# A transformer block with routed experts: a fixed region of rows per expert, batch 0 dispatched ahead of batch 1, six weight sets and own row buffers for the expert tiles

**Trace summary.** The page is one execution under the profiler, slowest core; times in us unless marked ns, Lnnn a source line. Parts: engine busy times, 40 slices in busy tenths (PEclk is TensorE's granted clock), DMA queues, the critical chain, the costliest instruction groups (busy, mean ns, idle before and its releaser), DMA issues.

```text
span 903.1 us, 16620 instructions
## 1 busy us (share of the span) xinstructions
PE 702.7 (78%) x4325; PEld 619.2 (69%) x4325; DVE 622.8 (69%) x1632; ACT 553.8 (61%) x1304; POOL 324.9 (36%) x384
## 2 busy tenths in 40 slices
PE   3828999999999999999999999936821565664640
PEld 2626888888888888888888888834621555654630
DVE  5516888888988888888888888886810433343437
ACT  2316887887888878888788887827410433342322
POOL 1307853333324434334333342343175122222141
PEclk9978999999999999999999999977965888787675
DMA  7796543534544355354353444200132354545434
GB/s 263 256 281 107 130 116 79 130 93 93 116 106 103 93 116 127 65 134 104 81 128 93 99 110 114 73 1 1 67 129 74 110 167 151 173 156 176 164 94 122
DMA packets 88671, 108.29 MB, mean 120 GB/s; under 512 B 47840, under 2 KB 68576, under 8 KB 86208
## 3 DMA queue, kind: packets, MB, share of 16 engines
q1 hardware_dynamic: 74048, 99.13, 41.2%
q10 hardware_dynamic: 12096, 3.65, 2.6%
q0 software_dynamic: 2496, 5.15, 1.6%
HBM read 48.32 MB, written 26.03 MB: 82 GB/s over the span
## 4 chain that ended last, share of the span: by engine, by line
PE 64%; DMA 11%; issue 9%; DVE 7%; POOL 3%; ACT 2%; SPq 2%; ACTq 2%; DVEq 0%; POOLq 0%
PE out_ps L1377 15%; PE score_ps L1344 15%; PE trans_ps L1359 14%; PE shared_ps L1391 6%; DMA k_hl<-split_scratch 3%; DMA y_scratch<-normed_rows,wqk 2%; PE shared_ps L1260 2%; PE score_ps L1260 2%; PE shared_ps L1261 2%; PE shared_ps L1262 2%; DMA q_hl<-split_scratch 2%; ACTq L752 2%; POOL y_scratch L678 1%; PE score_ps L1262 1%; PE score_ps L1261 1%
## 5 line engine op out<-in xcount | busy, mean ns | idle before, releaser
L761 ACT ACTIVATE probs<-score_ps,row_min 128x128 f32<-128x128 f32 (+7 forms) x256 | 190.1, 743 | 65.8 <-DVE row_min L1001 51.5
L1014 DVE TENSOR_TENSOR pT_lo<-trans_ps,pT_hi 128x512 fp32r<-128x512 f32 (+3 forms) x384 | 201.6, 552 | 17.9 <-ACT pT_hi L782 17.8
L782 ACT ACTIVATE pT_hi<-trans_ps 128x512 fp32r<-128x512 f32 (+3 forms) x384 | 185.4, 492 | 43.6 <-PE trans_ps L1359 31.8
L1001 DVE CUSTOM_DVE_ANT_0 score_ps<-score_ps,bias 128x128 f32<-128x128 f32 (+7 forms) x256 | 194.6, 760 | 24.7 <-PE score_ps L1344 21.3
L1359 PE MATMUL trans_ps<-ident,probs 128*128 128x128 f32 x1152 | 191.2, 275 | 2.3 <-DVE pT_lo L1014 1.9
L1344 PE MATMUL score_ps<-k_hl,q_hl 128*128 128x512 f32 (+2 forms) x768 | 184.0, 353 | 5.0 <-DMA k_hl<-k_hl 3.8
L579 POOL TENSOR_TENSOR acc<-acc,head_out 128x512 f32<-128x512 f32 x64 | 82.8, 1293 | 213.6 <-DVE head_out L1032 213.5
L1377 PE MATMUL out_ps<-pT_hi,v_hl 128*128 128x512 f32 (+2 forms) x384 | 156.7, 409 | 1.1 <-DVE pT_lo L1014 1.1
L1359 PEld LDWEIGHTS trans_ps<-ident,probs 128*128 128x128 f32 x1152 | 137.9, 141 | 26.5 <-DVE pT_lo L1014 11.9
L1344 PEld LDWEIGHTS score_ps<-k_hl,q_hl 128*128 128x128 f32 x768 | 135.7, 190 | 25.6 <-DMA k_hl<-k_hl 4.0
L1377 PE MATMUL out_ps<-pT_lo,v_hl 128*128 128x512 f32 (+2 forms) x384 | 133.3, 347 | 0.0
(11 more groups left out here) (183 smaller groups left out, 1197.9 us busy)
## 6 DMA issues: line engine op xcount, KB each, us to landing
q_hl<-k_hl SPq DMA_DIRECT2D x64, 256.0 KB, 3.7
k_hl<-k_hl SPq DMA_DIRECT2D x32, 512.0 KB, 4.3
k_hl<-split_scratch SPq DMA_DIRECT2D x32, 512.0 KB
v_scratch<-probs SPq DMA_DIRECT2D x16, 512.0 KB, 4.1
v_raw<-v_scratch SPq DMA_DIRECT2D x32, 256.0 KB, 4.6
split_scratch<-normed_rows SPq DMA_DIRECT2D x16, 512.0 KB, 5.6
q_hl<-split_scratch SPq DMA_DIRECT2D x14, 512.0 KB
normed_rows<-in_W_halves SPq DMA_DIRECT2D x16, 256.0 KB, 5.9
```

The costliest lines, as they stand in the source:

```text
L761: act.activation(probs[s % 4][:, 0:n], scores_of(s % QB)[:, 0:n], ACT.Exp, bias=row_min[:, s:s + 1], scale=-1.0, accum_out=row_sum[:, s:s ...
L782: act.activation(pT_hi[c][:, CH * g:CH * g + m, q * P:(q + 1) * P], trans_ps[k % 2][:, 0:m * P].rearrange("p (m q) -> p m q", q=P), ACT.Co ...
L1001: dve.tensor_tensor_reduce(out=ps, in0=ps, in1=bias_b[b][:, T - n:T], scale=1.0, scalar=3e38, op0=ALU.add, op1=ALU.min, accum_out=row_min[ ...
L1014: dve.tensor_tensor(pT_lo[c][dst], trans_ps[k % 2][:, 0:m * P].rearrange("p (m q) -> p m q", q=P), pT_hi[c][dst], ALU.subtract).then_inc(p ...
```

**Old kernel.**

| | before |
|---|---|
| median of 3 runs | 909.73 us |
| profiled execution, its own time | 905.23 us |
| span of its profile | 903.1 us |
| granted TensorE clock, mean over the span | 0.897 |
| TensorE busy | 702.7 us (78%) |
| VectorE busy | 622.8 us (69%) |
| ScalarE busy | 553.8 us (61%) |
| GpSimd busy | 324.9 us (36%) |

**Reference program.**

```python
def attention(x, Wq, Wk, Wv, Wo, bo, rel_pos_bias):
    q, k, v = heads(x @ Wq), heads(x @ Wk), heads(x @ Wv)
    logits = (q @ k.T + causal + pos_bias(rel_pos_bias)) / 64
    return softmax(logits) @ v  # heads merged, then @ Wo + bo

def moe(x, Wfc_s, bfc_s, Wproj_s, bproj_s, Wr, Wfc, bfc, Wproj, bproj):
    xf = x.reshape(2048, 128)
    shared = gelu(xf @ Wfc_s + bfc_s) @ Wproj_s + bproj_s
    topk_p, topk_i = top_k(softmax(xf @ Wr), 2)
    topk_p = topk_p / sum(topk_p)
    gate = zeros(2048, 8).at[rows, topk_i].add(topk_p)
    for e in range(8):
        h = gelu(xf @ Wfc[e] + bfc[e]) @ Wproj[e] + bproj[e]
        routed += h * gate[:, e:e + 1]
    return shared + routed

x = x + layernorm(attention(layernorm(x), ...))
x = x + layernorm(moe(layernorm(x), ...))
```

**Patch.** Slots are no longer packed tile by tile: each expert has a fixed region of 2048 rows in `rows_scratch`, so that the slot of a row of batch 0 needs no count of batch 1. Routing, slots and dispatch run per batch, batch 0's ahead of batch 1's, and the choice for both batches stands ahead of the shared expert's splits on VectorE. A table `tile_base` tells where each tile's rows begin. The empty rows, now 18432 of 520 bytes, are stored by SyncE's queue in 16 parts, one in each head, from rows in SBUF whose destinations GpSimd moves on. All 23 tiles have row buffers of their own, and there are six sets of weights. TensorE gets 68 further transposes of the identity during the first norm, the tiles' transposes stand one step earlier, and GpSimd adds the two results of a token.

```diff
-    NR = 6
+    NW = 6
+    RE = B * T
+    EA, EB = 7, 2
+    ROWS = H * P * (EA + EB)
+    assert ROWS >= (E - 1) * RE + (NT - RE // TS) * TS
...
-    rows_dram = nc.dram_tensor("rows_scratch", (NT * TS, ROW), f32, kind="Internal").ap()
-    y_dram = nc.dram_tensor("y_scratch", (2 * B * T + NT * TS, D), f32, kind="Internal").ap()
+    rows_dram = nc.dram_tensor("rows_scratch", (ROWS, ROW), f32, kind="Internal").ap()
+    y_dram = nc.dram_tensor("y_scratch", (2 * B * T + ROWS, D), f32, kind="Internal").ap()
...
+        halves = lambda a: [a[:, 0:2 * HID], a[:, 2 * HID:4 * HID]]
+        tile_w = [halves(flat(k_hl[0][:])), halves(flat(k_hl[1][:])), [q_hl[0][:], q_hl[1][:]],
+                  halves(flat(pT_lo[0][:])), halves(nT_hi[:]), halves(nT_lo[:])]
+        tile_bias = sb("tile_bias", [P, NT, 8])
+        rows_in = lambda a, i: a[:, i * NJ * ROW:(i + 1) * NJ * ROW].rearrange("p (j r) -> p j r", r=ROW)
+        in_wqk, in_bias = H * 2 * DH // (NJ * ROW), H * 2 * P // (NJ * ROW)
+        tile_rows = ([rows_in(flat(wqk[:]), i) for i in range(in_wqk)] + [rows_in(flat(bias_all[:]), i) for i in range(in_bias)]
+                     + [rows_in(flat(normed_rows[:]), 2 + i) for i in range(NT - in_wqk - in_bias)])
+        empty_a = wv[:, 0:EA * ROW].rearrange("p (j r) -> p j r", r=ROW)
+        empty_b = flat(normed_rows[:])[:, 3 * HID:3 * HID + EB * ROW].rearrange("p (j r) -> p j r", r=ROW)
...
+            def store_empty(h):
+
+                sp.wait_ge(empty_moved, h + 1)
+                for rows_of, lo, n in ((empty_a, 0, EA), (empty_b, H * P * EA, EB)):
+                    sp.dma_start(bass.AP(rows_dram.tensor, lo * ROW + h * (P * n * ROW), [[n * ROW, P], [1, n * ROW]]),
+                                 rows_of.rearrange("p j r -> p (j r)")).then_inc(rows_emptied, 16)
...
             def load_weights(i):
 
                 e = sp.value_load(tile_expert_i[0:1, i:i + 1], min_val=0, max_val=E - 1)
-                if i >= 3:
-                    sp.wait_ge(yT_ready, i - 2)
+                if i >= NW:
+                    sp.wait_ge(yT_ready, i - NW + 1)
+                elif i == NW - 2:
+                    sp.wait_ge(fc_psum, NCH * HB)
                 for part in range(2):
-                    sp.dma_start(tile_w[i % 3][part].bitcast(f32),
+                    sp.dma_start(tile_w[i % NW][part].bitcast(f32),
                                  bass.AP(split_dram.tensor, e * (2 * P * 2 * HID) + part * (P * 2 * HID),
-                                         [[2 * HID, P], [1, 2 * HID]])).then_inc(tile_w_loaded[i % 3], 16)
-                sp.dma_start(tile_bias[i % 3][:], bass.AP(W_bias.tensor, e * (P * 8), [[8, P], [1, 8]]))\
-                  .then_inc(tile_bias_loaded[i % 3], 16)
+                                         [[2 * HID, P], [1, 2 * HID]])).then_inc(tile_w_loaded[i % NW], 16)
+                sp.dma_start(tile_bias[:, i, :], bass.AP(W_bias.tensor, e * (P * 8), [[8, P], [1, 8]]))\
+                  .then_inc(tile_bias_loaded[i % NW], 16)
 
             def load_rows(i):
 
-                if i >= NR:
-                    sp.wait_ge(y_stored[(i - NR) % 2], 16 * NJ * ((i - NR) // 2 + 1))
-                sp.dma_start(tile_rows[i % NR], rows_dram[i * TS:(i + 1) * TS, :].rearrange("(j p) r -> p j r", p=P))\
-                  .then_inc(tile_rows_loaded[i % NR], 16)
+                first_row = sp.value_load(tile_base_i[0:1, i:i + 1], min_val=0, max_val=ROWS - TS)
+                if i >= NW:
+                    sp.wait_ge(xT_psum, i - NW + 1)
+                sp.dma_start(tile_rows[i], bass.AP(rows_dram.tensor, first_row * ROW, [[ROW, P], [P * ROW, NJ], [1, ROW]]))\
+                  .then_inc(tile_rows_loaded[i % NW], 16)
 
             sp.wait_ge(half_stored, 16 * HALVES)
             sp.wait_ge(scores_ready, H * S)
+            sp.wait_ge(oT_psum, H * B * NC)
             sp.wait_ge(table_ready, 1)
-            for i in range(3):
+            for i in range(NW - 2):
                 load_weights(i)
             sp.wait_ge(dispatched, 16 * 2 * NB)
-            for i in range(NR):
+            for i in range(NW - 2):
                 load_rows(i)
-            for i in range(3, NT):
+            for i in range(NW - 2, NT):
                 load_weights(i)
-                if i + NR - 3 < NT:
-                    load_rows(i + NR - 3)
+                load_rows(i)
...
+            def make_empty():
+
+                pool.wait_ge(wv_split, 1)
+                for rows_of, lo, n in ((empty_a, 0, EA), (empty_b, H * P * EA, EB)):
+                    then_wait(pool.memset(rows_of, 0.0))
+                    then_wait(pool.iota(empty_dest[:, 0:n], pattern=[[1, n]], base=2 * B * T + lo, channel_multiplier=n))
+                    then_wait(pool.tensor_copy(rows_of[:, :, D + 1].bitcast(i32), empty_dest[:, 0:n]))
+
+            def move_empty(h):
+
+                if isinstance(h, int) and h == 0:
+                    pool.sem_inc(empty_moved, 1)
+                    return
+                pool.wait_ge(rows_emptied, h * 32)
+                pool.sem_inc(pool_passed, 1)
+                for rows_of, n in ((empty_a, EA), (empty_b, EB)):
+                    dest = rows_of[:, :, D + 1].bitcast(i32)
+                    last = pool.tensor_scalar(dest, dest, P * n, None, ALU.add)
+                last.then_inc(empty_moved, 1)
...
             make_tables()
+            pool.wait_ge(nT_ready, NCH)
+            make_empty()
...
-            def dispatch():
-
-                pool.wait_ge(slots_ready, 1)
-                pool.wait_ge(fields_ready, 1)
-                pool.wait_ge(rows_emptied, 32)
+            def dispatch(b):
+
+                pool.wait_ge(slots_ready, b + 1)
+                pool.wait_ge(fields_ready, b + 1)
+                pool.wait_ge(rows_emptied, 32 * H)
                 for i in range(2):
-                    for t in range(NB):
+                    for t in range(QB * b, QB * (b + 1)):
                         pool.indirect_dma_start(rows_dram, bass.IndirectOffsetOnAxis(slot_u[i][:, t:t + 1], 0),
                                                 rows[i][:, t, :], None).then_inc(dispatched, 16)
...
-            copy_rows(0)
+            dispatch(0)
             copy_rows(1)
-            dispatch()
+            dispatch(1)
             for i in range(NT):
                 store_tile(i)
+
+            def sum_parts(c):
+
+                part = slice(CH * c, CH * (c + 1))
+                pool.wait_ge(y_loaded[c], 32)
+                pool.tensor_tensor(y_part[0][:, part, :], y_part[0][:, part, :], y_part[1][:, part, :], ALU.add).then_inc(y_summed, 1)
+
+            sum_parts(0)
+            sum_parts(1)
             for c in range(NCH):
                 root(3, CH * c, CH * (c + 1))
+                if c + 2 < NCH:
+                    sum_parts(c + 2)
...
-            act.wait_ge(empty_ready, 1)
-            act.dma_start(bass.AP(rows_dram.tensor, 0, [[ROW, P], [P * ROW, NT * NJ], [1, D + 1]]),
-                          empty_row[:].unsqueeze(1).broadcast_to([P, NT * NJ, D + 1])).then_inc(rows_emptied, 16)
-            act.dma_start(bass.AP(rows_dram.tensor, D + 1, [[ROW, P], [P * ROW, NT * NJ]]),
-                          empty_dest[:].bitcast(f32), allow_slow_non_contiguous=True).then_inc(rows_emptied, 16)
...
+            exp_logits(0)
             hidden_units(0, 0)
             normalise_moe_in(1)
             for c in range(NC, NCH):
                 nT_evac(1, c)
+            exp_logits(1)
             hidden_units(0, 1)
-            act.wait_ge(logit_ready, 1)
-            act.activation(rank[:], logit[:], ACT.Exp).then_inc(exp_ready, 1)
...
             for i in range(NT):
-                tile_units(i)
                 if i + 1 < NT:
                     tile_in(i + 1)
...
+            scale_and_offset(2, 0, QB)
+            dve.wait_ge(acc_added, H * B * NC)
+            moments(acc, QB, NB)
+            make_order()
+            for c in range(NC):
+                nT_evac(1, c)
+            add_normed(1)
+            take_logits(0)
+            scale_and_offset(2, QB, NB)
+            choose(0)
+            find_slots(0)
+            for c in range(NC, NCH):
+                nT_evac(1, c)
+            take_logits(1)
+            choose(1)
+            find_slots(1)
+            find_tiles()
...
+            def find_slots(b):
+
+                blocks = slice(QB * b, QB * (b + 1))
+                dve.wait_ge(rank_psum, b + 1)
+                then_wait(dve.scalar_tensor_tensor(
+                    out=place[:, blocks, :], in0=count[:, 0:E].unsqueeze(1).broadcast_to([P, QB, E]), scalar=float(RE),
+                    in1=shared_ps[:, QB * b * E:QB * (b + 1) * E].rearrange("p (t e) -> p t e", e=E), op0=ALU.mult, op1=ALU.add))
+                for i in range(2):
+                    then_wait(dve.tensor_tensor(place_of[:, blocks, :], place[:, blocks, :], pick[i][:, blocks, :], ALU.mult))
```

(166 more changed lines are left out.)

56 lines of the change are left out of this document (26 added, 30 removed).

**Forecast.** TensorE was taken to bound the heads, with gains where it starves: 14 + 20 + 52 + 1 - 3 = 84 us off 909.7 gave 826 us, lowered to 823 us for the clock; range 804 to 846 us.

**After the run.** Faster: a run takes 13.6% less time than it did.

The change makes the kernel faster: 787.51 us (median of 4 runs, 785.74 to 788.99) against 910.96 us for the kernel before beside it (median of 4, 909.36 to 913.86). The ratio is 0.864, with an interval of 0.861 to 0.867. The prediction of 823 us, 804 to 846 us, had the direction and was 36 us too slow.

The account below looks back on a forecast made before the run.

Parts of the forecast that it names:

- both fit into 5.2 us: Tiles: TensorE's 4.4 us and the DMA engines' 3.8 us a tile fit a 5.2 us step; 22 steps gain 52 us.
- The clock: TensorE: a clock that rises as the gaps close makes a little under 826 us likelier, so 823 us.
- Ahead of head 0: Before head 0: two stores of empty rows leave ScalarE's queue, which they held 14.10 us; 14 us gained.
- the allowance of 3 us: Heads: 16 replacement stores run where DMA has room; 3 us lost for them and GpSimd's extra work.
- the rival way to a slower kernel: Heads: empty rows ahead of loads cost 6 us each, tiles keep 7.5 us; 971 us, chance of slower 0.02.
- The dispatch: Dispatch: only 16 issues, 19 us, follow the second batch's slots; the shared expert then limits; 20 us gained.
- The last stage: Last stage, after the tiles: 1 us gained.

**Why the prediction was right on the stages and wrong on the tiles.**

**The main cause: the step of a tile fell from 7.55 to 3.78 us, 83 of the 118 us between the two traces, where 52 us had been forecast.** It fell because three hindrances were all taken away: six row buffers, which let the load of rows wait for a store and the load of weights wait behind it in the same queue; three weight sets; and the place of the next tile's transposes, behind this tile's products. The first was the largest: with own row buffers as the only change to the kernel before, the step fell from 7.55 to 5.07 us and the kernel took 855 us. Each of the three, put back alone into the changed kernel, costs 17 to 25 us in the tiles. What they are worth does not add up, as a step is set by the slowest of the loops:

| step, us | what holds the tiles | kernel |
|---|---|---|
| 7.55 | store, then load of rows, then load of weights, in one queue: 14.8 to 16.8 us for two tiles | before |
| 5.07 | by turns the late split of the next tile's rows (13 of 22 steps) and the three weight sets | before, own row buffers only |
| 4.91 | three weight sets | changed, three sets, rows queued three tiles ahead |
| 4.74 | next tile's rows split behind this tile's hidden units, TensorE idle 1.2 us | changed, old order of transposes |
| 4.53 | rows of tile i wait for the store of tile i - 6 | changed, six row buffers |
| 3.78 | two output buffers whose stores land late beside the weight loads; TensorE nearly full | changed |
| 3.32 | TensorE's own work | changed, half of the weights' bytes |

**The step that failed: "both fit into 5.2 us".** The prediction had taken the one step of the kernel before that waited for neither rows nor weights, 5.33 us from tile 0's first product to tile 1's, and carried it over to all 22. That step held 2.7 us of products at a granted clock of 0.50, no product of a second layer, and 2.0 us in which TensorE stood idle ahead of tile 1's products; the change moves the very transposes that this gap waited for ahead of the products. With that order alone taken back, the changed kernel took 809.8 us and a step 4.74 us; with it, 787.5 us and 3.78 us. The prediction's text does not mention the new order at all. Its own two other figures, 4.4 us of TensorE at a clock of 0.85 and 3.8 us of DMA engines a tile, were the better guide: the measured 3.78 us lies at the second, and with half of the weights' bytes the step fell to 3.32 us, TensorE's work at a clock of 1.00. The 5.2 us come near to what the own row buffers do alone in the kernel before, 5.07 us and a ratio of 0.935. That is in part luck, as this kernel took 5.2 to 5.3 us for each of its first four steps, at a granted clock of 0.70 from 700 to 720 us, and 4.71 to 4.79 us for 11 of the later ones.

**The clock.** TensorE's granted clock was 0.74 to 0.85 from 720 to 860 us in the kernel before, where TensorE was busy 83 of 140 us: stretches at 2.4 GHz (1.00) and at 1.2 GHz (0.50) by turns. In the changed kernel, busy 18 to 19 of 20 us, it was 1.00 from 680 to 740 us. TensorE's busy time for a like number of instructions fell from 23.34 us (146 of them) to 18.90 us (154). The prediction allowed 3 us for the clock. Its gain is inside the step, and no run parts it from that of the gaps.

**What holds the tiles now.** The loop over an output buffer: stores landed 2.2 us after their issue in the kernel before and 5 to 6.5 us after it in the changed one, at a DMA share of 1.02 to 1.04, and VectorE waited 19.0 us for them; with half of the weights' bytes it waited 4.1 us. One way round, from store to store of the same buffer, serves two tiles and took 7.4 to 8.9 us in the chain from 691 to 714 us. No run gave more output buffers, so whether the full DMA engines alone would hold the step near 3.8 us stays open. The Trainium skill says under "Trainium Kernel Development and Optimization", Key Constraints, that DMAs issued from the SP, ACT and POOL queues all run on the same 16 DMA engines and interleave. The traces agree: GpSimd's stores slowed when SyncE's weight loads filled the engines, though the two are in different queues. Its page "DMA: Bandwidth & Descriptors", Anatomy of one DMA, fits a DMA issued by GpSimd with 2.0 us plus its bytes over 436 GB/s, which gives an estimate of 2.15 us for the 64 KB of a store; the 2.2 us of the kernel before agree with it, and the 5 to 6.5 us measured beside the weight loads do not.

**Ahead of head 0: right in cause, with some luck in size.** Forecast 14 us for the two stores of empty rows in ScalarE's queue, one of which held it 14.10 us; the first exponential came 14.9 us earlier. The wait ahead of it shrank by 12.5 us only, from 14.05 to 1.50 us, and the other 2.4 us were gained before it. In that earlier stretch, from 20 to 40 us, TensorE's granted clock was 1.00 in place of 0.85 and 0.97, beside the 68 further transposes; no run took these out.

**The heads: the allowance of 3 us was not needed.** From the first exponential to the norm ahead of the experts both kernels took the same, 542.9 and 541.9 us, though 9.6 MB of empty rows are now stored in between. By GpSimd's additions to the result, 14 heads took 454.9 us before and 455.1 us after. TensorE was busy 200.0 of 200 us from 100 to 300 us in both, and the DMA share there rose only from 0.47 to 0.49. This was also the rival way to a slower kernel, 6 us lost per head; nothing of it happened.

**The dispatch: right in size, not in its parts.** Forecast 20 us, measured 18.9 us. The forecast took the 38.38 us of a wait in the chain for the 32 issues, let 16 issues of 19 us follow the second batch's slots, and had the shared expert limit. In the traces the 32 issues took 41.0 us in the kernel before (651.1 to 692.1 us) and 44.1 us in the changed one (612.6 to 656.8 us), mostly 1.27 us each. The second batch's slots stood there at 629.6 us, but GpSimd was at the first batch until 632.8 us and then copied rows until 635.5 us; the 16 issues behind that took 21.0 us. The last store of rows landed at 658.1 us, and TensorE, through with the shared expert's last transposes, stood idle 1.29 us until tile 0's rows were loaded. So the rows ended last, with the shared expert 1.3 us ahead of them. This rests on the two traces; no run undid it alone.

**The last stage: forecast 1 us, measured none.** VectorE does half of the additions, but the first chunk's results took 5.5 us to land in place of 3.5 us, and GpSimd's addition of 1.27 us now stands between them and VectorE.

**What to carry to other kernels.**

When a wait is removed from a pipeline, its next step time is the longest of the remaining loops, so list them all with their times from the trace (each engine's work at full clock, the loads' bytes at the best rate seen, each buffer's way round, each order of two operations within a step) before sizing the gain; one undisturbed step of the old kernel is a bound only if the change leaves its own gaps in place. Give transfers that nothing frees during the stage their own buffers, and look in the load queue for what stands behind a wait that it does not need: with three weight sets, a tile took 10.6 us with rows queued behind weights and 4.91 us with rows queued three tiles ahead. Where a wait has several conditions, compare the end of each with the start of the instruction, and do not go by the one that the profile names. A new order of operations on the consumer changes which place in the queue is safe.

**What the runs showed of the hardware that was not expected.**

One DMA with 5,888 four-byte pieces held ScalarE's queue for 14.10 us, 2.4 ns a piece, and the engine with it. The DMA engines were full at that time (a share of 1.11 from 50 to 60 us), and no run tells how long it would take beside idle ones. A store of 64 KB by indirect DMA took 2.2 us to land in the tiles of the kernel before, with the DMA engines at a share of 0.5, and 5 to 6.5 us at a share of 1.02 to 1.04 beside weight loads, where 351 to 375 GB/s were moved. The profile can name a load as the end of a wait that a split on VectorE ended: with own row buffers alone, 13 of 22 steps of TensorE began 0.1 us after the split, one of them 0.97 us after the weights that the profile named.
